# Pair sums of a recommendation model: eight rectangles in place of 26 columns

**Profile.** The page is one execution under the profiler, slowest core; times in us unless marked ns, Lnnn a source line. Parts: engine busy times, 40 slices in busy tenths (PEclk is TensorE's granted clock), DMA queues, the critical chain, the costliest instruction groups (busy, mean ns, idle before and its releaser), DMA issues.

```text
span 647.8 us, 12770 instructions
## 1 busy us (share of the span) xinstructions
PE 595.7 (92%) x4688; PEld 564.8 (87%) x4688; DVE 442.4 (68%) x1312; ACT 348.0 (54%) x964; POOL 420.0 (65%) x425
## 2 busy tenths in 40 slices
PE   2788585898999999999999999999999999999997
PEld 1567364898999998999899999999999999998997
DVE  5888565796877676767777677766776777666322
ACT  3566463575656455555555555655564656464212
POOL 6777777777767777777777777777777777300000
PEclk9989957898999999999999999999999999999999
DMA  4452315769864996299718992698359944973390
GB/s 133 120 152 77 82 52 184 296 208 390 314 250 125 308 326 227 63 323 338 260 50 293 332 303 59 237 332 304 110 184 332 320 147 129 314 284 138 122 364 35
DMA packets 30704, 139.54 MB, mean 215 GB/s; under 512 B 8851, under 2 KB 9107, under 8 KB 18355
## 3 DMA queue, kind: packets, MB, share of 16 engines
q1 hardware_dynamic: 17332, 111.46, 47.5%
q0 software_dynamic: 13312, 27.29, 15.0%
HBM read 126.12 MB, written 12.59 MB: 214 GB/s over the span
## 4 chain that ended last, share of the span: by engine, by line
PE 76%; POOL 9%; DVE 5%; issue 4%; ACT 3%; DMA 3%; SPq 0%; ACTq 0%; POOLq 0%
PE mp L674 19%; PE mp L676 19%; PE mp L675 19%; POOL G L396 8%; PE gp L780 8%; PE tp L764 6%; PE tp L789 3%; DVE X L612 2%; DMA G<-tables,idx_all 2%; PE tp L800 1%; DMA raw<-wstream 1%; ACT staged L475 1%; DVE B L557 1%; ACT X L531 1%; ACT R L539 1%
## 5 line engine op out<-in xcount | busy, mean ns | idle before, releaser
L396 POOL DMA_INDIRECT G<-tables,idx_all x416 | 417.4, 1003 | 137.6 <-issue 121.0
L475 ACT ACTIVATE staged<-mp,biases 128x256 f32<-128x256 f32 (+1 forms) x200 | 99.4, 500 | 180.8 <-PE mp L676 176.3
L531 ACT ACTIVATE X<-gp 32x108 f32<-32x108 f32 (+1 forms) x512 | 128.7, 251 | 45.2 <-PE gp L780 35.5
L612 DVE TENSOR_TENSOR X<-gp,X 32x108 f32<-32x108 f32 (+1 forms) x512 | 136.2, 266 | 16.0 <-ACT X L531 7.9
L780 PE MATMUL gp<-E 128*123 128x256 f32 x512 | 85.5, 294 | 7.2 <-DVE X L612 5.3
L674 PE MATMUL mp<-B,W 128*128 128x256 f32 (+2 forms) x272 | 82.2, 302 | 9.2 <-ACT staged L475 8.7
L674 PE MATMUL mp<-A,Wring 128*128 128x256 f32 (+1 forms) x288 | 88.6, 308 | 1.9 <-ACT staged L475 1.9
L560 DVE SCALAR_TENSOR_TENSOR E<-E,tp 128x512 fp32r<-128x512 f32 (+1 forms) x112 | 72.0, 644 | 20.8 <-ACT E L525 19.6
L676 PE MATMUL mp<-A,Wring 128*128 128x256 f32 (+1 forms) x288 | 85.7, 297 | 0.0
L675 PE MATMUL mp<-A,Wring 128*128 128x256 f32 (+1 forms) x288 | 85.6, 297 | 0.0
L780 PEld LDWEIGHTS gp<-E 128*123 128x123 f32 x512 | 71.5, 192 | 12.1 <-DVE X L612 9.0
(11 more groups left out here) (72 smaller groups left out, 1224.8 us busy)
## 6 DMA issues: line engine op xcount, KB each, us to landing
Wring<-w_split SPq DMA_DIRECT2D x42, 1024.0 KB, 5.8
A<-w_split SPq DMA_DIRECT2D x42, 1024.0 KB
G<-tables,idx_all POOLq DMA_INDIRECT x416
raw<-wstream SPq DMA_DIRECT2D x12, 512.0 KB, 6.0
w_split<-Wring SPq DMA_DIRECT2D x6, 1024.0 KB, 8.6
w_split<-A SPq DMA_DIRECT2D x6, 1024.0 KB, 8.8
raw<-wt SPq DMA_DIRECT2D x5, 512.0 KB, 3.7
raw<-xt SPq DMA_DIRECT2D x2, 384.0 KB, 3.9
```

The costliest lines, as they stand in the source:

```text
L396: pool.indirect_dma_start(G[:, t * D:(t + 1) * D], None, tables, bass.IndirectOffsetOnAxis(idx_all[:, U * TABLES + t:U * TABLES + t + 1], ...
L475: act.activation(staged[:, (ns - 1) % 2, 0:w], mp[:, mp_bank(st), 0:w], ACT.Relu, bias=biases[:, col:col + 1]).then_inc(block_emptied, 1)
L531: act.activation(dst, src[:, :, 0], ACT.Copy).then_inc(gp_act, 1)
L612: last = dve.tensor_tensor(dst, src[:, :, 1], dst, ALU.add)
```

**Timings so far.**

| what | value |
| --- | --- |
| median of three runs (lowest) | 653.92 us (653.03 us) |
| profiled execution: own time | 649.92 us |
| profiled execution: span | 647.8 us |
| TensorE (PE) busy | 595.7 us, 92% |
| VectorE (DVE) busy | 442.4 us, 68% |
| ScalarE (ACT) busy | 348.0 us, 54% |
| GpSimd (POOL) busy | 420.0 us, 65% |
| chain that ended last, by engine | PE 76%, POOL 9%, DVE 5%, issue 4%, ACT 3%, DMA 3% |

**Computes.**

```python
concat = jnp.concatenate([bottom[:, None, :], jnp.transpose(emb, (1, 0, 2))], axis=1)   # (B, 27, 128)
inter = jnp.einsum('bnd,bmd->bnm', concat, concat)
ti, tj = jnp.tril_indices(NUM_TABLES + 1, -1)
inter_flat = inter[:, ti, tj]                                  # 351 pairs
pad = jnp.zeros((numerical_input.shape[0], 1), dtype=bottom.dtype)
y = jnp.concatenate([bottom, inter_flat, pad], axis=1)         # 128 + 351 + 1 columns
for w, b in top_params[:-1]:
    y = jax.nn.relu(y @ w.T + b)
w, b = top_params[-1]
return y @ w.T + b
```

**Patch.** The 26 columns of pairs are grouped into eight rectangles of two to four items. A rectangle that holds items a to b-1 covers for each of them all items from a+1 on, so some entries are the sum of an item with itself or a pair that another column of the same rectangle has already. The rows of the first top layer's weights for those entries are zero. Z has 383 entries and a zero pad per sample instead of 351 and a pad, and the third pair tile has 128 rows instead of 96.

```diff
 PAIR_TILES = 3
-PAIR_ROWS = [P, P, PAIRS + 1 - 2 * P]
+PAIR_COLS = [(23, 26), (19, 23), (15, 19), (11, 15), (7, 11), (5, 7), (3, 5), (0, 3)]
+PAIR_SLOTS = sum((b - a) * (ITEMS - 1 - a) for a, b in PAIR_COLS)
+PAIR_ROWS = [P, P, PAIR_SLOTS + 1 - 2 * P]
...
-def pair_at(n):
-
-    return sum(ITEMS - 1 - i for i in range(n + 1, COLS))
+def pair_at(lo):
+
+    return sum((b - a) * (ITEMS - 1 - a) for a, b in PAIR_COLS if a > lo)
...
-        Z = sb("Z", [P, S, PAIRS + 1], F32)
+        Z = sb("Z", [P, S, PAIR_SLOTS + 1], F32)
...
                     seg, f = a
                     dve.wait_ge(tp_act, TP_A[TP_AT[st]])
                     rows = WIDE[seg] // S
-                    for n in fwd_columns(f):
-                        if n < COLS:
-                            last = dve.tensor_tensor(Z[0:rows, :, pair_at(n):pair_at(n) + COLS - n],
-                                                     R[0:rows, n, :, n + 1:ITEMS],
-                                                     R[0:rows, n + 1:ITEMS, :, n].rearrange("q m s -> q s m"), ALU.add)
+                    for lo, hi in PAIR_COLS:
+                        if lo in fwd_columns(f):
+                            at, w = pair_at(lo), ITEMS - 1 - lo
+                            dst = Z[0:rows, :, at:at + (hi - lo) * w].rearrange("q s (n m) -> q s n m", m=w)
+                            last = dve.tensor_tensor(dst, R[0:rows, lo:hi, :, lo + 1:ITEMS].rearrange("q n s m -> q s n m"),
+                                                     R[0:rows, lo + 1:ITEMS, :, lo:hi].rearrange("q m s n -> q s n m"),
+                                                     ALU.add)
                     last.then_inc(pairs_added, 1)
...
-                    f = max(f for f in range(FWDS) for n in fwd_columns(f) if n < COLS and pair_at(n) < P * (k + 1))
+                    f = max(f for f in range(FWDS) for lo, _ in PAIR_COLS if lo in fwd_columns(f) and pair_at(lo) < P * (k + 1))
                     pe.wait_ge(pairs_added, FWDS * seg + f + 1)
...
-    pairs = [sorted((place[n], place[m])) for n in reversed(range(COLS)) for m in range(n + 1, ITEMS)]
-    order = [D + j * (j - 1) // 2 + i for i, j in pairs]
-    cols = list(range(D)) + order + [TOP_IN - 1]
+    slots = [(n, m) for a, b in PAIR_COLS for n in range(a, b) for m in range(a + 1, ITEMS)]
     w0 = np.zeros((1024, 4 * P), np.float32)
-    w0[:, :TOP_IN] = v["tw0"][:, cols]
+    w0[:, :D] = v["tw0"][:, :D]
+    w0[:, D + PAIR_SLOTS] = v["tw0"][:, TOP_IN - 1]
+    for at, (n, m) in enumerate(slots):
+        if m > n:
+            i, j = sorted((place[n], place[m]))
+            w0[:, D + at] = v["tw0"][:, D + j * (j - 1) // 2 + i]
```

More of the change, by code:

```diff
@@ L582, in step @@
                     dve.memset(E[:, :, :, ITEMS:ITEM_PITCH].bitcast(F32), 0.0).then_inc(pads, 1)
-                    dve.memset(Z[:, :, PAIRS:PAIRS + 1], 0.0).then_inc(pads, 1)
+                    dve.memset(Z[:, :, PAIR_SLOTS:PAIR_SLOTS + 1], 0.0).then_inc(pads, 1)
                 elif kind == "split":
```

**Forecast.** The prediction took TensorE to bound the kernel, busy 69.54 us of 70 in a covered stretch. Only the head's gain counted: 0.5 us off 653.9 gave 653.4 us, between 651.0 and 655.2 us.

**Effect.** Change in run time: -0.38%.

The kernel got faster by a little: 650.14 us as the median of 20 runs against 653.04 us for the kernel before in the same comparison, a ratio of 0.9962 with a 95% interval of 0.9946 to 0.9978. That is 2.5 us, between 1.4 and 3.5 us. The ratio is estimated from the fast runs, which leaves out one run of before at 966.42 us, and is not the quotient of the two medians (0.9956).

The account below looks back on a forecast made before the run.

Parts of the forecast that it names:

- the part that it was forecast for: Pair sums on VectorE in the head, before the first top layer: shorter sums take 0.5 us off the kernel's time.
- the third tile: First top layer: growing the third pair tile from 96 to 128 rows costs nothing, as its matmuls still stream 256 columns.
- the six rectangles that matter in the head: Head, VectorE: six rectangles of 1384 elements replace the last 19 columns, about 2.95 us instead of 3.78.
- the price per element of the columns: VectorE pair sums: about 146 ns an instruction plus 1.8 ns an element, if the new access pattern keeps that rate.
- The head: Before the first top layer nothing covers the pair sums; TensorE starts up to 0.8 us earlier, 0.5 us counted.
- the last rectangle: Head: 312 elements add 0.71 us after ScalarE's last eviction at 98.57, ending pair sums about 99.3 instead of 100.07.
- The covered pair sums: Other seven segments: VectorE gains 1 to 1.2 us in each, worth nothing there because they lie behind TensorE.

**Why the prediction was wrong.**

**The main cause.** Most of the gain does not come from the pair sums but from a side effect of the change: the third pair tile grew from 96 to 128 rows, so all matmuls of the first top layer have the same row count, and TensorE's stream ran faster. With the 26 columns kept and only that tile filled up with zeros the kernel took 0.9962 of the time before, the same ratio as the whole change. With the eight rectangles kept and the tile cut back to 96 rows it took 0.9991 (0.997 to 1.0013), so what the rectangles give by themselves, some 0.6 us, is not clear of the noise. That the kernel got faster was forecast, but the part that it was forecast for is the smaller one, so the right direction is in part luck.

**The step that failed.** The prediction said of the third tile that its matmuls still stream 256 columns, and priced the step from 96 to 128 rows at nothing. In the last segment, where no other work is woven in, the first top layer's 96 matmuls took 11.34 us with 96 rows in one tile of four and 10.87 us with 128 in all: 118 ns from start to start against 113 ns. The layers behind it gained too, though their rows did not change: from the first matmul of that stream to the last matmul of all it is 50.95 us before (594.32 to 645.27) and 50.32 us after (595.56 to 645.88), 0.63 us less. With the columns and 128 rows it is 50.32 us too, with the rectangles and 96 rows 50.96 us. In a middle segment, where other work is woven in, the layer gained less. TensorE's timeline of before, then of after, first and last matmul of the layer in such a segment:

```profile
254.82 0.39 PE L674 MATMUL mp<-B,W 128*128 128x256 f32 x1
...
269.05 0.28 PE L676 MATMUL mp<-B,W 96*128 96x256 f32 x1
```

```profile
256.16 0.39 PE L678 MATMUL mp<-B,W 128*128 128x256 f32 x1
...
270.26 0.28 PE L680 MATMUL mp<-B,W 128*128 128x256 f32 x1
```

That is 14.23 us against 14.10. The price is small per matmul but lies on the engine that is almost never idle there, so nothing covers it. The sum can be read from the first matmul of this layer in the second segment to the last matmul of all: 186.93 to 645.27 before, 188.44 to 645.88 after, and 190.41 to 646.64 with the columns and 128 rows. That is 458.34, 457.44 and 456.23 us. With the rectangles and 96 rows it is 459.30 us (187.94 to 647.24). The stretch of after holds one wait of 0.7 us for gathered rows, and that of the rectangles with 96 rows one of 1.1 us; the other two hold none. TensorE's waits of after in it:

```profile
PE tp L768 <- DMA G<-tables,idx_all: 0.7, 1, 0.7
```

So 1.6 to 2.1 us of the 2.5 are seen directly with 128 rows, and 0.1 us with the rectangles and 96 rows, each without its wait. The rest lies in the first segment or within the uncertainty of the comparison; which, no run decides.

The Trainium skill, on the page "TensorE: Matmul & The Clock Gate", section "LDWEIGHTS (loading the stationary operand)", says that the time of a weight load goes by its columns and not by its rows. The durations of the loads agree: in the last segment's layer those of 96 and of 128 rows take 187 to 191 ns alike. Two groups of weight loads of before there (count, then busy us, mean ns, idle before):

```profile
L675 PEld LDWEIGHTS mp<-B,W 128*128 128x128 f32 x24 | 4.5, 189 | 0.0
...
L675 PEld LDWEIGHTS mp<-B,W 96*128 96x128 f32 x8 | 1.5, 191 | 0.0
```

The starts do not follow: with one tile of 96 rows among three of 128 the stream of loads and matmuls ran 5 ns a step slower. The mistake was to price the tile by the columns that it streams and not to ask for the distance between starts.

**The rectangles themselves.** The prediction put the six rectangles that matter in the head at 2.95 us, by the price per element of the columns less 0.42 us for overlap; they took 3.24 us. Without that deduction the price gives 3.37 us, so the price held roughly and the deduction was too generous. VectorE gained 0.54 us there instead of 0.8.

**The head.** The prediction counted 0.5 us. From the first transposition of X to the first top layer the head became 0.3 us shorter (8.91 to 8.62 us). The prediction let the last rectangle start right behind ScalarE's last eviction and end some 0.7 us later. That eviction ended at 98.25 us, but VectorE was still busy with the rectangles ahead of the last one and ended at 99.42 us, 1.17 us behind it. With 4.4 us of VectorE work added in that place about 4 us arrived at the end, though that work also held up a gather. That the head's pair sums lie open is borne out, the size was too large. No run shows the 0.3 us at the end of the kernel by itself.

**The covered pair sums.** The prediction said that the other seven segments gain nothing, as they lie behind TensorE. This held to within 0.07 us a segment. From the first transposition of X to the next matmul of the first top layer, TensorE's timeline has 378.68 to 390.62 us before, 379.65 to 391.56 after, 381.49 to 393.39 with the columns and 128 rows, and 379.60 to 391.47 with the rectangles and 96 rows. That is 11.94, 11.91, 11.90 and 11.87 us. At 128 rows the rectangles gain nothing there, at 96 rows 0.07 us, at most 0.5 us over seven segments.

**What stays open.** What sets the pace of 113 or 118 ns is not shown. A whole stream at 113 ns was seen with 128 rows throughout, in all five kernels that have them, but between transpositions most stretches with 128 rows ran at 118 ns. With 96 rows in one tile of four no stretch ran at 113 ns. With 96 rows in all four tiles the last segment's stream ran at 118 ns and two short stretches at 113, so 96 rows do not rule the fast pace out, and the change of row count is not needed for the slow one. That kernel's time, 0.9955 (0.9931 to 0.9979), was not the slower one that its intervals ask for, and no run explains it. The measured times go rather with the mixing: the kernels in which some layer mixes 96 and 128 rows lie at 0.9991 and 0.9992 of the time before, itself such a kernel, and those with equal rows in each layer and no added work between 0.9955 and 0.9973. As the 95% ranges overlap, this is not shown.

**What to carry to other kernels.**

On an engine that is full, look for what a change does to that engine's own stream, however small, before what it takes off another one: up to 5 ns a matmul was worth more here than 18 instructions fewer per segment on VectorE. Read start-to-start distances in the timeline, not the durations. A ragged last contraction tile can be filled up with zero rows at no cost in streamed columns, and here that alone was worth 0.4%.

**What the runs showed of the hardware.**

- At a granted clock of 1.00 an unbroken stream of 96 matmuls of 256 columns started one every 113 ns with 128 rows throughout (five traces), and one every 118 ns with 96 rows in one tile of four (two traces) or in all (one trace). The records show 0.28 us for each in both cases. Cut into stretches of 12 or 24 by transpositions, the matmuls ran at either pace where all rows were equal, and at 118 ns only where they were mixed (0 of 84 stretches fast).
- Beside a VectorE addition of 4096 elements (4.41 us) an indirect gather on GpSimd took 5.57 us instead of about 1 us and ended 0.8 us after it. This run alone does not show what they share.
- Twenty runs of the changed kernel spread from 647.14 to 653.73 us, more than the effect studied, while the same undisturbed streams repeat from kernel to kernel to 0.01 us.
